# Two buffers for the loaded halves of the expert weights in the attend stage

### What is the reference?

```python
# x, ctx: [16, 256, 512]; 16 heads of 32; 16 experts of 256 hidden channels, 4 chosen per token
x = x + xattn(layernorm(x), ctx, mask, Wq, Wkv, Wo, nbias)
#   xattn: t = relu(scores / sqrt(32)) ** 2, masked; t / (t.sum + 1e-32); @ V; @ Wo.T
x = x + ffn(layernorm(x), w_gate, w1_e, w3_e, w2_e, w1_s, w3_s, w2_s)
#   ffn: sigmoid gate, best 2 of 4 groups, top 4 experts, SwiGLU of each, weighted; plus a shared SwiGLU
```

### What was edited?

`expert_part` gets two buffers, with a semaphore each, and a half goes to the buffer of its number modulo two. Two halves are loaded ahead of the loop instead of one. Behind the stores of half n comes the load of half n+2, where the load of half n+1 was; it waits for the low part of half n. The buffers of the high and low parts stay single. The loops for B < HEADS, which never ran here, go away.

```diff
-        part = sb("expert_part", [P, HALF])
+        part = sb("expert_part", [P, 2, HALF])
...
+        part_loaded = [sem(f"part_loaded{n}") for n in range(2)]
...
+        def turn_of(i, n):
+
+            return ((nth_half(i) if isinstance(i, int) else 0) + n) % 2
+
+        def loads_of(i, n):
+
+            return (nth_half(i) + n) // 2 + 1 if isinstance(i, int) else i + 2
...
-            def load_part(e, h, nth):
-                load(part[:], pick(parts, e, h), part_low_ready, nth, part_loaded)
+            def load_part(e, h, turn, nth):
+                load(part[:, turn, :], pick(parts, e, h), part_low_ready, nth - 1, part_loaded[turn])
...
-            load_part(0, 0, 0)
+            load_part(0, 0, 0, 0)
+            load_part(0, 1, 1, 1)
 
             def body(i, back=True, ahead2=True, more=True):
+                count = len(halves(i))
                 split = [(*half, nth_half(i) + n) for n, half in enumerate(halves(i))]
+                after = halves(i + 1)[0:2] if not isinstance(i, int) or i + 1 < HEADS else []
+                ahead = [(*half, (nth_half(i) if isinstance(i, int) else 0) + n, nth_half(i) + n)
+                         for n, half in enumerate(halves(i) + after)][2:]
+                ahead = [(e, h, turn % 2, nth) for e, h, turn, nth in ahead] + [None] * (2 - len(after))
...
                 store_part(*split[0])
-                load_part(*split[1])
+                if ahead[0]:
+                    load_part(*ahead[0])
...
-                store_part(*split[1])
-                for half in split[2:]:
-                    load_part(*half)
-                    store_part(*half)
-                if more:
-                    load_part(i + 1, 0, split[-1][2] + 1)
+                for n in range(1, count):
+                    store_part(*split[n])
+                    if ahead[n]:
+                        load_part(*ahead[n])
...
-            def expert_low(nth):
+            def expert_low(nth, turn):
                 at_least(pool, part_high_ready, nth + 1)
                 at_least(pool, part_stored, 32 * nth)
-                nc.gpsimd.tensor_tensor(part_low[:], part[:], part_high[:].bitcast(F32),
+                nc.gpsimd.tensor_tensor(part_low[:], part[:, turn, :], part_high[:].bitcast(F32),
                                         ALU.subtract).then_inc(part_low_ready, 1)
...
-            def expert_high(nth):
-                at_least(act, part_loaded, 16 * (nth + 1))
+            def expert_high(nth, turn, loads):
+                at_least(act, part_loaded[turn], 16 * loads)
                 at_least(act, part_stored, 32 * nth)
-                copy(part_high[:], part[:]).then_inc(part_high_ready, 1)
+                copy(part_high[:], part[:, turn, :]).then_inc(part_high_ready, 1)
```

More of the change, by code:

```diff
@@ L77, in stage_attend @@
     HALF = W // 2
-    assert JOBS == HEADS + SHARED_PARTS
+    assert JOBS == HEADS + SHARED_PARTS and B == HEADS
     scale = float(HEAD_DIM) ** -0.5
@@ L132, in stage_attend @@
         consts_loaded = sem("consts_loaded")
-        x_loaded, ctx_loaded, mask_loaded, res_loaded, part_loaded = (
-            sem(n) for n in ("x_loaded", "ctx_loaded", "mask_loaded", "res_loaded", "part_loaded"))
+        x_loaded, ctx_loaded, mask_loaded, res_loaded = (
+            sem(n) for n in ("x_loaded", "ctx_loaded", "mask_loaded", "res_loaded"))
+        part_loaded = [sem(f"part_loaded{n}") for n in range(2)]
         xn2_kept, base_stored, xn2t_stored, part_stored = (
@@ L263, in _ @@
             back_stores(B - 1, None)
[L264 to L267, removed]
             sp.wait_ge(xn2_kept, 16 * B)
@@ L311, in body @@
                     context_low(i + 1)
-                expert_low(nth_half(i))
+                expert_low(nth_half(i), turn_of(i, 0))
                 if back:
@@ L318, in body @@
                     inverse_std(0, i + 2, var1, eps1, rstd1)
-                expert_low(nth_half(i) + 1)
+                expert_low(nth_half(i) + 1, turn_of(i, 1))
                 output_low(i, 2)
@@ L322, in body @@
                 for n in range(2, len(halves(i))):
-                    expert_low(nth_half(i) + n)
+                    expert_low(nth_half(i) + n, turn_of(i, n))
             context_low(0)
@@ L334, in _ @@
             inverse_std(1, B - 1, var2, eps2, rstd2)
-            for nth in range(nth_half(B), nth_half(HEADS)):
-                expert_low(nth)
         @block.tensor
@@ L606, in body @@
                 square(i, 0)
-                expert_high(nth_half(i))
+                expert_high(nth_half(i), turn_of(i, 0), loads_of(i, 0))
                 if more:
@@ L626, in body @@
                 relu(i, 3)
-                expert_high(nth_half(i) + 1)
+                expert_high(nth_half(i) + 1, turn_of(i, 1), loads_of(i, 1))
                 square(i, 3)
@@ L640, in body @@
                 for n in range(2, len(halves(i))):
-                    expert_high(nth_half(i) + n)
+                    expert_high(nth_half(i) + n, turn_of(i, n), loads_of(i, n))
             staged = [probs[:, n, :, :, :].rearrange("p t h s -> p (t h s)").rearrange("p (c d) -> p c d", c=C)
@@ L674, in _ @@
             gate_out(B - 1)
-            for nth in range(nth_half(B), nth_half(HEADS)):
-                expert_high(nth)
         @block.vector
```

### Where does the old version spend its time?

One profiled execution on the slowest core, in us unless ns is written; L12 is line 12 of the kernel. 1 busy time (PEld: TensorE's weight loads), 2 busy tenths in 40 slices (PEclk: granted clock), 3 DMA queues, 4 the chain that ended last, 5 costly groups with the idle time before them and its releaser, 6 DMA issues. The chain is left out here.

```text
span 1875.6 us, 38477 instructions
## 1 busy us (share of the span) xinstructions
PE 1630.2 (87%) x11844; PEld 1350.0 (72%) x11845; DVE 1137.8 (61%) x1798; ACT 685.2 (37%) x1084; POOL 712.5 (38%) x892
## 2 busy tenths in 40 slices
PE   5888998989999974679948999999999999979992
PEld 4666776767777753669837888888888888868881
DVE  4777777777677763999713444444444444437775
ACT  4556666665666653111102222222222222221210
POOL 1444433443344333089212222222222222217776
PEclk9999999999999987789969999999999999999996
DMA  4465555455555555412235455655555556539987
GB/s 176 163 214 198 207 204 195 171 186 201 182 173 209 178 187 192 170 46 79 69 106 179 176 174 179 213 202 179 178 175 174 179 180 221 190 110 326 313 260 221
DMA packets 104906, 343.84 MB, mean 183 GB/s; under 512 B 12928, under 2 KB 14976, under 8 KB 99456
## 3 DMA queue, kind: packets, MB, share of 16 engines
q1 hardware_dynamic: 77600, 211.87, 31.9%
q0 software_dynamic: 27232, 131.09, 21.0%
HBM read 610.30 MB, written 132.12 MB: 396 GB/s over the span
## 5 line engine op out<-in xcount | busy, mean ns | idle before, releaser
L63 PE MATMUL up_ps<-expert_weights,rows_t 128*128 x1728 | 435.2, 401 | 10.6 <-issue 10.6
L63 PEld LDWEIGHTS up_ps<-expert_weights,rows_t 128*128 128x128 f32 x1728 | 316.6, 190 | 72.0 <-issue 11.0
L746 DVE TENSOR_TENSOR probs<-probs,bound 128x1024 f32<-128x1024 f32 x128 | 186.4, 1497 | 93.6 <-ACT probs L560 93.6
L1390 POOL DMA_INDIRECT rows<-xn_rows,token_of_place x144 | 145.9, 1013 | 222.9 <-PE rows_ps L1426 195.5
L1542 DVE TENSOR_TENSOR hidden<-up_ps,silu_g 128x256 f32<-128x256 f32 x144 | 61.2, 425 | 275.8 <-ACT silu_g L1512 275.8
L63 PE MATMUL down_ps<-expert_weights,hidden_t 128*128 x864 | 219.9, 390 | 1.0 <-DVE hidden_t L1546 1.0
L63 PEld LDWEIGHTS down_ps<-expert_weights,hidden_t 128*128 128x128 f32 x864 | 162.1, 188 | 34.8 <-issue 1.3
L1627 POOL DMA_INDIRECT picked_rows<-sorted_y,place_of x128 | 147.4, 1151 | 71.7 <-issue 38.7
L1512 ACT ACTIVATE silu_g<-up_ps 128x256 f32<-128x256 f32 x144 | 55.4, 385 | 324.4 <-PE up_ps L63 324.4
L301 POOL TENSOR_TENSOR expert_part_low<-expert_part,expert_part_high 128x1536 fp32r<-128x1536 f32 x36 | 142.2, 3949 | 71.4 <-ACT expert_part_high L599 71.4
L1502 ACT CAST rows_t<-rows_ps 128x512 fp32r<-128x512 f32 x144 | 84.5, 587 | 227.6 <-PE rows_ps L1426 227.6
(11 more groups left out here) (193 smaller groups left out, 2688.3 us busy)
## 6 DMA issues: line engine op xcount, KB each, us to landing
expert_weights<-weights_high POOLq DMA_DIRECT2D x144, 1536.0 KB
expert_weights<-weights_low POOLq DMA_DIRECT2D x144, 1536.0 KB
sorted_y<-result SPq DMA_DIRECT2D x144, 256.0 KB, 2.0
expert_part<-in_w_experts SPq DMA_DIRECT2D x36, 768.0 KB, 6.5
weights_high<-expert_part_high SPq DMA_DIRECT2D x36, 768.0 KB, 3.3
weights_low<-expert_part_low SPq DMA_DIRECT2D x36, 768.0 KB, 4.0
ctx_in<-in_ctx_t SPq DMA_DIRECT2D x16, 512.0 KB, 4.0
x_in<-in_x SPq DMA_DIRECT2D x16, 512.0 KB, 6.2
```

What stands on the lines that cost most here:

```text
L63: instruction = nc.tensor.matmul(out, left, right, start=(first and n == 0 and k == 0), stop=(last and n == len(pairs) - 1 and k == 2))
L746: nc.vector.tensor_tensor(x, x, bound[:, st:st + 1, :].to_broadcast([P, 4, S]), ALU.min).then_inc(masked, 1)
L1390: pool.indirect_dma_start(rows[:, b % 4, :], None, xn2_rows, bass.IndirectOffsetOnAxis(ap=plan["token"][:, b:b + 1], axis=0), bounds_check ...
```

### How long did it take before?

| what | value |
| --- | --- |
| median of 3 runs | 1871.2 us (1869.38 to 1873.55) |
| profiled execution | 1877.24 us, its span 1875.6 us |
| busy share of the span: PE, DVE, ACT, POOL | 87%, 61%, 37%, 38% |
| mean granted clock of TensorE | 0.949 |
| load instructions of `expert_part` | 36, issued from 19.5 us to 718.0 us |
| one batch of the loop, between scores at 362.23 us and 403.96 us | 41.73 us |

### What was predicted before the run?

The attend loop was taken as set by TensorE and the ScalarE, VectorE and GpSimd chain between its matmuls. Gains of 3.3 + 1.5 = 4.8 us took 1871.2 us to 1866.4 us, range 1863.0 to 1871.0 us.

### Did it help?

Change in run time: -0.34%.

| | kernel before | changed kernel |
| --- | --- | --- |
| median | 1873.36 us (1868.47 to 1879.21, 19 runs) | 1866.98 us (1864.28 to 1871.27, 19 runs) |
| ratio to before, 95% interval | | 0.9966 [0.9957, 0.9975] |
| span of the profiled execution | 1875.6 us | 1866.1 us |
| mean granted clock of TensorE | 0.949 | 0.948 |

The change makes the kernel faster by 6.4 us, 0.34%, with an interval of 4.7 to 8.1 us. More runs of the kernel before also raised its own median from the 1871.2 us of three runs.

A forecast was written before the change was run, and what follows sets the result against it.

The forecast's parts named there:

- the mechanism that it named: Attend stage: ScalarE's three waits for expert weight loads, 5.5 us in all, go, as the half is there long before.
- the loop gains and loses nothing: Attend loop: the load lands in about 6.5 us, its conversion starts without wait, so the second buffer gains and costs nothing.
- 0.7 us of the longest wait would stay: Last batch: the low store ends near 688.8 us, ScalarE is free at 688.09 us; 0.7 us of 3.97 us stays.
- The sum: Three first conversions behind batches with a third half: 3.3 us in the last batch plus 1.5 us in batches 1 and 2.
- the forecast 4.8 us: Whole kernel: the gain claimed from the three ScalarE waits, 3.3 + 1.5 = 4.8 us.
- Why the wait of batch 15 is on the path: Last batch: behind ScalarE's 3.97 us wait, TensorE waits up to 5.6 us for ScalarE's scores, so it is on the path.
- The way to the other side: Start: the second load, 768 KB and 6.5 us, holds up the first batch, giving 1872.9 us; thought unlikely.
- the earlier base: Whole kernel before the change: 1871.2 us, the median of three runs, from which the forecast gain was subtracted.

### Why was the prediction right?

The prediction was 1866.4 us for a measured 1866.98 us, by the mechanism that it named. **The main cause of the gain: ScalarE no longer stands still for a load of expert weights behind the batches with a third half.** Batches 0, 1, 14 and 15 split three halves of the weights beside their own work, the others two. Before, it waited three times, 0.77 us each in batches 1 and 2 and 3.97 us in batch 15; with two buffers it waits for no load. With those loads put back late, and two halves kept ahead everywhere else, the kernel took 1874.46 us, which is the time of the kernel before (ratio 1.0006 [0.9995, 1.0018]).

- **That the loop gains and loses nothing: right.** The prediction said that a conversion inside the loop starts with its half long landed, and that each load keeps its place in the queue. Over the middle of the stage, 12 batches of the loop, the changed kernel takes 513.0 us, and two kernels with a single buffer, which differ from the kernel before only in batch 15, take 513.0 and 513.1 us. The kernel before took 514.5 us there, 1.5 us of which are one slow matmul group that no other profile has at that place.
- **That 0.7 us of the longest wait would stay, for the store of the half before: right, with 0.45 us.** The buffer of the high part is single, so its conversion waits for both stores. The wait changed its releaser from the load to the store, as forecast from the time at which the store was issued.
- **The sum, 3.3 us from batch 15 and 1.5 us from batches 1 and 2: each term was a little too small.** The wait of batch 15 shrank by 3.52 us, and its conversion starts 3.51 us sooner behind the conversion of the third half of batch 14. From there to the end of the stage the traces show 4.1 us, and 3.7 us in a second profile of the same kernel; what goes beyond 3.5 us is scatter as far as these traces tell. In batches 1 and 2 they show 1.9 us against the kernel before and 2.4 us against the two-buffer kernel with the loads put back late. Each of the two waits of 0.77 us had held its conversion up by 0.87 us. A further cost stands behind the wait of batch 1: the query products there took 4.4 to 4.6 us in all five profiles that have this wait and 3.1 us in the three that don't, with a granted clock of 0.79 before and 1.00 in the changed kernel from 104 to 108 us. TensorE's idle time in front of them was 3.55 us before and 1.34 us after, but 1.3 us of the difference went into the key products before them (4.43 us for 3.10 us). Of all this, 0.1 to 0.3 us reaches the next conversion. The three waits shrink by 5.06 us together and the two stretches by 6.0 us, or 5.6 us in the second profile. The medians say 6.4 us once and 4.0 us in a repetition, with intervals that overlap from 4.7 to 6.0 us, so they don't settle whether the gain is above the forecast 4.8 us.
- **Why the wait of batch 15 is on the path: this step was incomplete.** The prediction took it from TensorE, which stood up to 5.6 us for ScalarE's relu in front of its scores. With the relu moved ahead of the waiting conversion in the single-buffer kernel, the scores waited 0.17 us, but the end of the stage shrank by only 2.0 us in the trace, and the median changed by nothing clear of noise (ratio 0.9997 [0.9986, 1.0008]): VectorE then stood idle 5.97 us, for the inverse deviation of the second normalisation, which GpSimd computes behind the low part of the same half. With both engines reordered a single buffer took 58.1 us for the end of the stage, where two buffers take 58.3 and 58.7 us and the kernel before 62.4 us, and gained 4.0 us in all (ratio 0.9979 [0.9964, 0.9994]). The sum was not hurt by it, since two buffers make the half early for both engines.
- **The way to the other side, a second load ahead of the loop that holds up the start: it did not happen.** The first conversion stands 0.5 us later in the changed kernel's profile, and 0.2 to 1.2 us later in the other six profiles, two with one buffer among them (0.6 and 1.1 us); from 20 to 46 us the granted clock was 0.90 in the profile before and 0.87 in that of the changed kernel.
- **Against the earlier base** of three runs, 1871.2 us, the forecast gain of 4.8 us led to the right time partly by luck: more runs put the kernel before at 1873.4 us, 2.2 us higher, and the gain measured beside them was larger than the forecast by 1.6 us. In the repetition the changed kernel took 1869.54 us, 3.1 us above the forecast.

The Trainium skill has "Double-buffer for performance: Overlap DMA with compute" among the Best Practices of "Trainium Kernel Development and Optimization". The traces agree for three of the 36 halves, and for the other 33 a single buffer had already overlapped them.

### What carries over to other kernels?

A second buffer is worth about the sum of the waits that end on its load, and where these are few, read each one and what stands behind it; the places that matter are likely to be the irregular ones (first, last, batches with extra work), not the steady loop. Before buying memory for it, look at what was queued behind the waiting instruction, on its own engine and on the engine that takes its result: reordering both gained as much in the last batch here, and reordering one moved most of the wait to the other engine and gained about half as much in its trace. When the buffer of the next step stays single, the wait for its store is what remains, and it can be sized from the time at which that store is issued.

### What did the runs show of the hardware?

In these traces VectorE and GpSimd hold each other up. The mask pair (two instructions that each read two inputs in SBUF) on VectorE took 4.61 us beside GpSimd's low part and ended 2.21 us behind it, and took 2.33 us away from it; the normalisation pair took 4.03 us beside it and 1.00 us alone, and ended 0.74 us behind it. In the other direction GpSimd's addition of 128x2 numbers took 1.17 us beside VectorE's mask and 0.20 us alone. The Trainium skill states in "SBUF — State Buffer", section "SBUF: two separate sides", that VectorE and GpSimd share a port pair, and that of two instructions that both need it the first to start holds it for its whole length, while the other waits. The 2.21 us behind the low part, for a pair that takes 2.33 us, agree with it.

Within the steady loop a single query product group took 4.6 us instead of 3.1 us in each of the eight traces, at five different batches (324 to 537 us), and the conversions behind it kept their distance to within 0.1 us. In the kernel before it stood at 494.54 us, with a granted clock of 0.66 from 494 to 499 us. A second such group in batch 14 of the kernel before, at 661.73 us, with 0.66 from 661 to 666 us, moved what followed by 1.5 us. What sets the batch, no run shows.
